# A second normalisation in two VectorE instructions per row block, in a fused graph network kernel

**Profile.** One profiled execution on the slowest core, in us unless ns is written; L12 is line 12 of the kernel. 1 busy time (PEld: TensorE's weight loads), 2 busy tenths in 40 slices (PEclk: granted clock), 3 DMA queues, 4 the chain that ended last, 5 costly groups with the idle time before them and its releaser, 6 DMA issues. The chain is left out here.

```text
span 1342.3 us, 18205 instructions
## 1 busy us (share of the span) xinstructions
PE 937.1 (70%) x4673; PEld 637.7 (48%) x4673; DVE 1138.8 (85%) x2712; ACT 879.1 (65%) x1976; POOL 951.3 (71%) x928
## 2 busy tenths in 40 slices
PE   1236465565568999888888873377878886899990
PEld 1224333333345666555556642144555653477770
DVE  5879989989999889999999999999999999634440
ACT  1577787777668678677787686688777776521220
POOL 7888888888548877888888864578888732017775
PEclk9657768666669999899999995688888887899995
DMA  4545335333533223432332323335564421467740
GB/s 131 87 94 160 104 110 174 102 116 111 175 118 102 80 101 115 147 104 98 104 131 100 126 69 102 121 115 194 156 197 151 158 96 42 155 199 226 249 159 32
DMA packets 72489, 171.52 MB, mean 128 GB/s; under 512 B 19635, under 2 KB 26315, under 8 KB 72418
## 3 DMA queue, kind: packets, MB, share of 16 engines
q1 hardware_dynamic: 53602, 151.21, 34.9%
q0 software_dynamic: 18816, 19.51, 5.4%
HBM read 105.95 MB, written 71.03 MB: 132 GB/s over the span
## 5 line engine op out<-in xcount | busy, mean ns | idle before, releaser
L942 ACT ACTIVATE work<-x_in,minus_mean_rstd,rstd 128x128 f32<-128x128 f32 x588 | 235.1, 481 | 193.1 <-DVE minus_mean_rstd L1218 193.1
L856 POOL DMA_INDIRECT x_in<-in_x,gather_index x196 | 204.3, 1042 | 64.2 <-issue 63.3
L1021 ACT ACTIVATE h<-x,minus_mean_rstd,rstd 128x128 f32<-128x128 f32 x588 | 234.6, 483 | 0.0
L969 ACT ACTIVATE work<-work,minus_mean_rstd,rstd 128x128 f32<-128x128 f32 x588 | 234.4, 481 | 0.0
L1141 PE MATMUL ps<-h1T,UW 128*128 128x512 f32 x224 | 141.4, 771 | 126.5 <-DVE h1T L1305 126.5
L842 POOL TENSOR_TENSOR x_beta<-x_in,beta_row 128x896 f32<-128x896 f32 x84 | 179.0, 2133 | 8.3 <-DVE x L1275 7.2
L281 DVE BATCH_NORM_STATS2 stats<-x_in 128x6 f32<-128x256 f32 x336 | 140.9, 421 | 32.5 <-DMA x_in<-in_x,gather_index 32.5
L1109 PE MATMUL ps<-ident,h 128*128 128x128 f32 x392 | 64.8, 315 | 124.2 <-ACT h L1021 123.8
L1058 PE MATMUL ps<-uT,W 128*128 128x512 f32 x224 | 106.7, 602 | 56.8 <-ACT uT L962 29.6
L845 POOL TENSOR_TENSOR work<-work,gamma_row 128x896 f32<-128x896 f32 x35 | 75.3, 2152 | 96.7 <-ACT work L969 96.7
L1141 PEld LDWEIGHTS ps<-h1T,UW 128*128 128x128 f32 x224 | 53.6, 258 | 187.6 <-DVE h1T L1305 139.3
(11 more groups left out here) (111 smaller groups left out, 2083.0 us busy)
## 6 DMA issues: line engine op xcount, KB each, us to landing
x_in<-in_x SPq DMA_DIRECT2D x56, 448.0 KB, 3.7
out<-y SPq DMA_DIRECT2D x56, 448.0 KB, 4.2
key_row<-in_keys SPq DMA_DIRECT2D x28, 448.0 KB, 5.7
e_in<-in_e SPq DMA_DIRECT2D x14, 448.0 KB, 6.0
v_scratch<-v SPq DMA_DIRECT2D x14, 448.0 KB, 5.7
edge_part_scratch<-hidden SPq DMA_DIRECT2D x14, 448.0 KB, 6.4
h_src_scratch<-h SPq DMA_DIRECT2D x14, 448.0 KB, 6.8
v_window<-v_scratch SPq DMA_DIRECT2D x14, 448.0 KB, 4.4
```

Of the source, the lines that this page charges most:

```text
L856: pool.indirect_dma_start(out=X[(s + 3) % 4][:, u, :], out_offset=None, in_=x, in_offset=bass.IndirectOffsetOnAxis(ap=IX[n % 2][:, u:u + 1 ...
L942: ins = act.activation(W[s % 4][:, u, :], X[s % 4][:, u, :], ACT.Relu, bias=nb[:, 0, u:u + 1], scale=rs[:, 0, u:u + 1])
L969: ins = act.activation(W[(s - 2) % 4][:, u, :], W[(s - 2) % 4][:, u, :], ACT.Identity, bias=nb[:, 1, u:u + 1], scale=rs[:, 1, u:u + 1])
L1021: ins = act.activation(H1[q % 2][:, u, :], Z[q % 4][:, u, :], ACT.Relu, bias=nb[:, 2, u:u + 1], scale=rs[:, 2, u:u + 1])
```

**Starting point.**

- time, median of 3: 1345.75 us (1345.01 to 1346.95)
- profiled execution: time / span: 1344.09 us / 1342.3 us
- VectorE (DVE) busy: 1138.8 us, 85%
- GpSimd (POOL) busy: 951.3 us, 71%
- TensorE (PE) busy: 937.1 us, 70%
- ScalarE (ACT) busy: 879.1 us, 65%
- DMA engines, mean busy: q1 34.9%, q0 5.4%
- mean granted TensorE clock: 0.838

**Reference program.**

```python
# N, E, D = 50000, 12500, 128; hidden width 512
h = relu(layernorm(x))
u = segment_sum(h[src], dst) + segment_sum(e, dst)      # [N, D], dst sorted
out = relu(u @ W1 + b1) @ W2 + b2 + h
x1 = x + ((out - mean(out)) * rsqrt(var(out) + eps)) * gamma + beta   # the second normalisation
h1 = relu(layernorm(x1))
msg = silu(concat(h1[src], e) @ mw1 + mb1)
agg = segment_sum(msg, dst)
y = x1 + h1 + silu(concat(h1, agg) @ uw1 + ub1) @ uw2 + ub2
```

**Patch.** The ScalarE pass and both tensor passes with gamma and x_beta go. In their place VectorE computes, per block of 128 rows, `w = (w - mean) * gamma` and `x1 = w * rstd + x_beta`, with mean and rstd as one value per partition read from memory. The statistics buffers become a ring of four, since the mean is now read two ticks after it was taken; the wait that protects `rstd` changes with it. The multiplication stands before the statistics of `work`, the second instruction behind them.

```diff
-    def mul_on_pool(q):
-        return kinds[q] == DENSE and q >= src_span - 2 and (q % 2 == 1 or q < MSG0 - 2 or q > NQ - 8)
...
-        ST = [sb(f"stats_{i}", [P, 3, G + 1, 3]) for i in range(2)]
+        ST = [sb(f"stats_{i}", [P, 3, G + 1, 3]) for i in range(4)]
...
                     pool.tensor_tensor(XB[(s - 1) % 4][:], X[(s - 1) % 4][:], each(BT), ALU.add).then_inc(x_beta, 1)
-                if exists(s - 3) and mul_on_pool(s - 3):
-                    pool.wait_ge(n_done, t.at(lambda q: q + 1, 3))
-                    pool.tensor_tensor(W[(s - 3) % 4][:], W[(s - 3) % 4][:], each(GM), ALU.mult).then_inc(mul_done, 1)
...
-                if exists(s - 2):
-                    act.wait_ge(g_done, t.at(lambda q: q + 1, 2))
-                    for u in range(G):
-                        ins = act.activation(W[(s - 2) % 4][:, u, :], W[(s - 2) % 4][:, u, :], ACT.Identity,
-                                             bias=nb[:, 1, u:u + 1], scale=rs[:, 1, u:u + 1])
-                    ins.then_inc(n_done, 1)
...
-                        last = 7 if exists(s - 7) else 5 if exists(s - 5) else 3
-                        dve.wait_ge({7: h1_done, 5: n_done, 3: h_done}[last], t.at(lambda q: q + 1, last))
+                        last = 7 if exists(s - 7) else 3
+                        dve.wait_ge({7: h1_done, 3: h_done}[last], t.at(lambda q: q + 1, last))
...
-                if exists(s - 4) and not mul_on_pool(s - 4):
-                    dve.wait_ge(n_done, t.at(lambda q: q + 1, 4))
-                    dve.tensor_tensor(W[s % 4][:], W[s % 4][:], each(GM), ALU.mult).then_inc(dve_mul_done, 1)
+                if exists(s - 4):
+                    w, mean = W[s % 4], ST[(s - 2) % 4]
+                    for u in range(G):
+                        ins = dve.scalar_tensor_tensor(out=w[:, u, :], in0=w[:, u, :], scalar=mean[:, 1, u, 1:2], in1=GM[:],
+                                                       op0=ALU.subtract, op1=ALU.mult)
+                    ins.then_inc(mul_done, 1)
...
-                    if j == 3 and exists(s - 4):
...
-                        dve.tensor_tensor(Z[s % 4][:], W[s % 4][:], XB[s % 4][:], ALU.add).then_inc(z_done, 1)
+                if exists(s - 4):
+                    dve.wait_ge(mul_done, t.at(lambda q: q + 1, 4))
+                    dve.wait_ge(x_beta, t.at(lambda q: q + 1, 4))
...
+                    w, rs = W[s % 4], RS[s % 2]
+                    for u in range(G):
+                        ins = dve.scalar_tensor_tensor(out=Z[s % 4][:, u, :], in0=w[:, u, :], scalar=rs[:, 1, u:u + 1],
+                                                       in1=XB[s % 4][:, u, :], op0=ALU.mult, op1=ALU.add)
+                    ins.then_inc(z_done, 1)
```

More of the change, by code:

```diff
@@ L143, in stores @@
         return sum(16 for i in range(q % 2, min(q + 1, NQ), 2) if kinds[i] in which)
-    def mul_on_pool(q):
-        return kinds[q] == DENSE and q >= src_span - 2 and (q % 2 == 1 or q < MSG0 - 2 or q > NQ - 8)
-    def pool_muls(q):
-        return sum(mul_on_pool(i) for i in range(q + 1))
     def dense_row(q):
@@ L321, in gnn_program @@
         g_done = sem("g_done")
-        n_done = sem("n_done")
         mul_done = sem("mul_done")
-        dve_mul_done = sem("dve_mul_done")
         z_done = sem("z_done")
@@ L822, in _ @@
         def _(pool):
-            for t in (0, 1):
+            for t in range(4):
                 pool.memset(ST[t][:], 1.0)
@@ L1191, in chain @@
                     return
-                st, rs, nb = ST[(s - 1) % 2], RS[(s - 1) % 2], NB[(s - 1) % 2]
+                st, rs, nb = ST[(s - 1) % 4], RS[(s - 1) % 2], NB[(s - 1) % 2]
                 var, r, a, b = (CS[:, i] for i in range(4))
@@ L1231, in step @@
                     if exists(s):
-                        stats = pair_stats(dve, ST[s % 2], 0, X[s % 4], j)
+                        stats = pair_stats(dve, ST[s % 4], 0, X[s % 4], j)
                     chain(t, 3 + j)
@@ L1259, in step @@
                     if exists(s - 2):
-                        stats = pair_stats(dve, ST[s % 2], 1, W[(s - 2) % 4], j)
+                        stats = pair_stats(dve, ST[s % 4], 1, W[(s - 2) % 4], j)
                     if j < 3:
                         chain(t, 9 + j)
-                    if j == 3 and exists(s - 4):
[L1264 to L1274, removed]
-                        dve.tensor_tensor(Z[s % 4][:], W[s % 4][:], XB[s % 4][:], ALU.add).then_inc(z_done, 1)
+                if exists(s - 4):
+                    dve.wait_ge(mul_done, t.at(lambda q: q + 1, 4))
+                    dve.wait_ge(x_beta, t.at(lambda q: q + 1, 4))
+                    if s >= 8:
+                        dve.wait_ge(h1_done, t.at(lambda q: q + 1, 8))
+                        if is_kind(s - 8, DST):
+                            dve.wait_ge(zh_done, t.at(lambda q: number(q) + 1, 8))
+                        if is_kind(s - 8, DENSE):
+                            dve.wait_ge(y_done, t.at(lambda q: number(q) + 1, 8))
+                    w, rs = W[s % 4], RS[s % 2]
[3 more added lines that the diff above has]
+                    ins.then_inc(z_done, 1)
                 if exists(s - 4):
@@ L1278, in step @@
                     for j in range(PAIRS):
-                        stats = pair_stats(dve, ST[s % 2], 2, Z[s % 4], j)
+                        stats = pair_stats(dve, ST[s % 4], 2, Z[s % 4], j)
                 if stats is not None:
```

**Predicted.** VectorE was taken to bound the kernel until about 1130 us. Added 306 us less 218 us removed gave 88 us; less 22 us of idle time filled, +66 us, so 1412 us, range 1370 to 1446.

**After the run.** The kernel now needs 4.8% more time.

The changed kernel takes 1410.09 us (median of 4 runs, 1407.53 to 1414.92) against 1345.51 us for the kernel before on the same chip: ratio 1.0482, 95% interval 1.0452 to 1.0513. The profiled execution took 1407.53 us with a span of 1405.7 us.

The account below looks back on a forecast made before the run.

Parts of the forecast that it names:

- What bounds the kernel: Until about 1130 us: VectorE sets the pace, busy 166.65 of 168.8 us; the removed 234.4 us ScalarE pass lies mostly off path.
- The cost of one new instruction: Each new 128x128 VectorE instruction with a scalar from memory: 0.13 us columns, 0.2 us fixed, 0.08 us overlapped, estimated 0.26 us.
- The sum of the added work: VectorE's added work over all ticks: 84 x 14 = 1176 new instructions at 0.26 us each, 306 us.
- The stall behind GpSimd: VectorE beside GpSimd's 35 gamma multiplications: each 2.152 us pass stops VectorE for its whole length, so 75 us go.
- The idle time: VectorE's waits before the x_in statistics (32.5 us) and before y (34.4 us): partly filled, 22 us taken off.
- The other side: Free scalar, 0.20 us issue: 235 us added, VectorE gains 17, about 30 us idle removed, about 1333 us; chance of faster 0.09.

**Why the prediction was right, and where its steps were off.**

The forecast was 1412 us (1370 to 1446), mostly slower; 1410.09 us was measured (before: 1345.51; ratio 1.0482, 1.0452 to 1.0513).

**Main cause.** The two VectorE passes over 7 x 128 columns became 14 instructions of 128 columns per tick, each with its own fixed part and each fetching a per-partition scalar from memory, and VectorE is the engine that sets the pace. With the 14 instructions replaced by two plain passes, and everything else of the change kept, the kernel took 1281.3 us, where the kernel before took 1343.0 and the changed one, by its ratio of 1.0482, 1407.7: the 14 cost 126 us. About half of that is the number of instructions (with constants as scalars, same number and shapes: 1339.9 us, so 59 us over the plain passes) and half the scalar from memory (the other 68 us). What the change takes off GpSimd gives back nearly half of it: the kernel before became 59 us faster when its 35 multiplications by gamma moved from GpSimd to VectorE.

**What bounds the kernel: right.** The ScalarE pass was judged to lie mostly off the path because VectorE was busy for 166.65 of 168.8 us in the middle of the kernel. With gamma wholly on VectorE the kernel took 1284.1 us with the ScalarE pass and 1281.3 us without it (and with mean and 1/std left out). 234 us of ScalarE's work were worth about 3 us, and the intervals overlap.

**The cost of one new instruction: right.** 0.26 us from start to start had been estimated from a plain pass's 1.04 ns a column and the length of the one similar setup instruction; 0.26 was measured (seven in 1.90 us, one of them 0.339 us long). With a constant it is 0.20 us, so the scalar from memory costs 0.06 us each time. The Trainium skill, "VectorE: DVE Perf Modes", section "The TRN2 errata — SBUF-src ops pay a fixed extra latency per instruction", says that a fixed cost falls on each instruction and that many small tiles pay it per tile; its 58 cycles beside one column a cycle at 0.96 GHz make 0.19 us for 128 columns, an estimate. The trace agrees with that for the constant scalar (0.20 us); for the scalar from memory the measured 0.26 us decides.

**The sum of the added work: too small.** 306 us were forecast for the 1176 new instructions, 342.3 us recorded. 1176 x 0.26 leaves out that the record of the last instruction of each group runs 0.08 us into its successor (168 groups, 1.92 us each, 323 us), and that about 20 us of stall behind GpSimd now fall inside these instructions: the longest took 2.88 us where the median is 0.34.

**The stall behind GpSimd: right in kind and, for this change, in size.** A record of 6.20 us for a 21-element step of the chain, where the same step takes 0.18 us elsewhere, had been read as VectorE standing still while GpSimd passes over tensors, so that 35 removed passes of GpSimd would give VectorE 75 us. In the changed kernel the records of the chain shrank by 118.4 us and those of the `equal` instructions, which compare row keys, grew by 12.9, together 105.5 us less; set against that are 20 us of stall in the new instructions and 11 us in a small copy of the keys, which leaves 74.5 us. That the size comes out so exactly is partly luck, since stall moves between instructions when their order changes. The decisive test is the other one: with all multiplications by gamma moved to VectorE, which adds 38 us to the full engine, the kernel before becomes 59 us faster (1284.1 us), with 88 us less in the same two kinds of record. That is 13 us more than the 75.3 us of the passes themselves, and more than had been expected of that run (18 to 33 us faster).

What was put too broadly is that a GpSimd pass stops VectorE for its whole length. In the changed kernel a GpSimd pass of 2.12 us ran from 166.66 us; VectorE's y, which reads the matmul's result and one tile, took its usual 1.07 us beside it, and only the chain step at 168.08 us was held, for 0.74 us instead of 0.18:

```profile
166.66 2.12 POOL L834 TENSOR_TENSOR x_beta<-x_in,beta_row 128x896 f32<-128x896 f32 x1
...
166.89 1.07 DVE L1283 TENSOR_TENSOR y<-ps,x 128x896 f32<-128x896 f32 x1
...
168.08 0.74 DVE L1188 TENSOR_SCALAR chain<-chain 128x21 int32<-128x21 int32 x1
```

In these traces VectorE stands still from its first instruction of the sensitive kind, up to the end of the pass and of all passes right behind it (6.20 us for three). Where VectorE's instruction came first, the pass on GpSimd got longer instead (3.33 us instead of 2.1). The Trainium skill, "SBUF — State Buffer", section "Who interferes with whom", says that VectorE and GpSimd share a port pair as a lock, which VectorE wants for instructions with two inputs in SBUF or in the two-port modes; with at most one such input, outside those modes, it does not contend. The trace agrees: the statistics kept 0.42 us in every kernel here, and the held ones were chain steps, `equal`, the small copy and some of the new instructions.

**The idle time: nearly the right size, for the wrong reason.** 22 us of VectorE's waits were to be filled, partly because ScalarE is relieved; 34.3 us went. ScalarE's relief did not do it: with two plain passes and no ScalarE pass the idle time was 1276.2 - 1084.9 = 191.3 us, with the ScalarE pass in place 1279.2 - 1085.1 = 194.1 us. Two waits shrank, each with something else. The wait before y, mostly for TensorE, fell from 34.4 to 22.8 us as soon as the multiplications by gamma left GpSimd, with the ScalarE pass in place, and is 22.0 us in the changed kernel. The wait before the x_in statistics, for the loads and gathers of x, was 32.5 us before and 32.8 and 32.1 us in these two faster kernels, and went only when VectorE got slower: 14.5 us with 14 constant-scalar instructions, 11.8 us in the changed kernel. That a fuller VectorE comes to this wait later, when more of x has landed, fits these numbers; it was not tested by itself.

**The other side.** If the scalar had cost nothing and the new instructions had come 0.20 us apart, the kernel was to take about 1333 us and be faster. That is the run with constants, at 1339.9 us, ratio 0.9984 (0.9963 to 1.0005): within 7 us of it, and no clear difference. The idle time did fall by the 30 us that were put into that sum (203.5 to 170.3 us), but, by the two kernels with plain passes, not through ScalarE's relief.

**Two errors cancel.** VectorE's busy time grew by 97.7 us where 88 were forecast, and its idle time fell by 34.3 us where 22 were. 97.7 - 34.3 = 63.4 us against the forecast 66. With the 20 us of stall counted once, the records give 323 us added, 142.8 us of two passes and 74.5 us of stall gone, so 105 us; records that overlap count once in busy time, and 97.7 are left. The mechanism was right, but that the forecast came within 2 us of the measured time is luck.

**What to carry to other kernels.**

When one engine is full, count what a fusion does to the number of instructions on that engine, not how many passes it saves elsewhere: here 234 us less on ScalarE brought about 3 us, and twelve more short instructions a tick cost 126 us with their scalars. The scalar of these instructions is one value per partition, so one that differs from block to block took one instruction per block; when VectorE is full, a ScalarE that is not can do that part for almost nothing (about 3 us here). And read the mean duration of tiny instructions: where it is several times that of the undisturbed one, another engine holds this one, and moving that engine's pass onto the full one can be the faster choice (59 us here).

**What the runs showed of the hardware.**

A per-partition scalar read from memory costs 0.06 us per instruction over a constant, at 128 columns (0.26 against 0.20 us start to start) and as much at 896 (1.141 and 1.131 us against 1.082 and 1.071 for plain passes, where the kind of instruction changes too).

A GpSimd tensor pass of 2.1 us can hold VectorE for nearly all of its length, also when it comes alone: beside one from 854.29 us on, in the kernel before, a 21-element step on VectorE took 1.91 us instead of 0.16. Beside 33 of the 35 gamma passes there was such a held record. Passes that follow one another hold on: 6.20 us for three.

When the 35 passes went, 75.3 us of GpSimd's work, the held records on VectorE lost 88 us. About 61 us of them had stood beside the gamma passes themselves; most of the rest stood beside the passes for x + beta (about 129 us before, 105 after, estimates from overlaps in the timelines). Why those hold less once the gamma passes are gone is open.
